# The projection of a fused Strassen kernel: where the 1x1 mixing, the sum y + z, the adapter and x + bias are done

## The chip, the core and the metric

The kernel runs on one core of a Trainium2 chip. The metric is the device time of one execution in microseconds, and a profile of one execution gives each instruction of the five engines: TensorE (PE, with its weight loads PEld), VectorE (DVE), ScalarE (ACT), GpSimd (POOL) and SyncE (SP). A name with a q, as ACTq, is an engine's sequencer, which issues DMAs.

## What is computed

Two layers stand behind each other, for N = 32 samples of 128 channels and 2048 places. `c = conv(x) + ctx` is a grouped convolution with a context row. The projection and its adapter, the part that matters here, make

```
y  = x + c @ kernel + bias + (lora A, B of the sample's batch, and a shared pair)
z  = agg_w @ y + agg_b          # 1x1 mixing over channels, weights mixed per sample
out = y + z + gate(z) * (attention of z over 512 slots, through two small matrices)
```

`kernel` is 2048 x 2048, `agg_w` 128 x 128 for each sample. The last line is `attend`, which reads z and y + z from DRAM.

## The kernel before

Three stages run one after another: `convolve` writes c, `project` makes z and y + z, `attend` the rest. All products are made of float32 numbers split in a high part (rounded, by ScalarE) and a low part (the difference, by VectorE): high x high, high x low and low x high. A low half is thus the fruit of a high half, and TensorE takes both.

`project` does Strassen's scheme over the two halves of rows and columns, seven products in place of eight. It walks 64 steps: pass q = 0 to 3 over HN = 16 pairs of samples, `t = 16 q + m`. A step takes a sample and half of its columns (HALF = 1024). Passes 0 to 2 have two products a step, pass 3 has one. A product is two windows of 24 matmuls (units k, four chunks of 128 rows), so a step has windows j = 0 to 3, or 0 and 1 in pass 3. For each window ScalarE makes `chi` (`high`, L927) and VectorE `clo` (`low`, L1095). Beside the windows stand, in each step:

- `adapter(t)` (L1222): four matmuls of the adapter's rows `axp` with its B, `bhi` and `blo`, into banks 6 and 7; VectorE adds them to y (`y_adapter`). B is loaded for four samples at a time by `load_b` on ScalarE's queue, into `braw`, which lies over `blo`; it waits for the semaphore `lora_mm` of the step before.
- `z_of(t-1)` (L1211): six matmuls of the mixing, with `agh`, `agl`, `yh`, `yl`. It stands behind window 0. `y_high` (ScalarE) and `y_low` (VectorE, L1138 and L1139) make its operands out of y, which is whole when `y_product` (L1111) has added the last product of step t-1.
- `z_copy` (ScalarE, L979) takes z to `zo` and stores it; `z_use` (VectorE) takes statistics and adds y + z into y's own tile (L1148); `yz_store` stores it.
- `x_bias(t)` (GpSimd, L861 to L869): x + bias, and in passes 2 and 3 plus a part kept from an earlier pass. `keep`, `part_add` and `part_store` deal with such parts, `c11` and `c22`, held in DRAM.
- `mix(t)` (GpSimd, L841 to L849): sums or differences of c's halves, in place in `raw`, one or two a step, and `make_pair`, which makes sums of the kernel's quarters for the next pass.
- SyncE's loads, in the order c, adapter rows, x, parts. x goes to one of two tiles (a ring of four in pass 3) and waits for the landing of the store of y + z from that tile.

At a seam between passes (steps 15 and 16, 31 and 32, 47 and 48) the kernel's quarters are loaded anew, in four pieces of 2 MB (two at the last seam), each when its window is done (`kernel_load`, L1022), and split by `kernel_high` (L1031) and `kernel_low` (L1157). In pass 3 GpSimd also loads eight pieces of `attend`'s weights, split by `weights_high` and `weights_low` (L1163).

The order on each engine is written out by hand, in loops over t and j; semaphores do the rest. An engine works in order, so what waits holds all that is behind it.

## Time and profile before

| | us |
|---|---|
| median of 3 runs | 2630.48 |
| lowest and highest | 2625.18, 2631.6 |
| profiled execution | 2626.71 |
| its span | 2625.0 |
| of the span, projection | 405.3 to 1945.2 |
| TensorE matmul busy | 2450.4 (93%) |
| VectorE busy | 1692.4 (64%) |
| ScalarE busy | 711.9 (27%) |
| GpSimd busy | 881.7 (34%) |

Matmuls are pipelined and overlap, so a busy share near 100% can hide what a matmul costs: the count of matmuls in a stretch and its length tell more. The idle time of an engine counts only where TensorE then stands.

### The profile page before, as it was taken

The numbers are of one execution on the slowest core, as the hardware profiler recorded it, in microseconds if no ns is written. First come the engines' busy times: TensorE is split into PE (matmuls) and PEld (weight loads), VectorE is DVE, ScalarE is ACT, GpSimd is POOL, SyncE is SP. The second block draws the span as 40 slices with busy tenths as digits, with TensorE's granted clock in tenths as the row PEclk, the third lists the DMA queues.
The fourth block names the chain that finished last, engine by engine and source line by source line (L and its number), as shares of the span: only waits on it lengthen the run. The fifth ranks groups of instructions, "written<-read, shape, count | busy, mean of one in ns | idle before, by whom it ended". The sixth has DMA issues, their size and how long they took to land. (4 is left out here: it accounts for less than half of the span.)

```text
span 2625.0 us, 37639 instructions
## 1 busy us (share of the span) xinstructions
PE 2450.4 (93%) x14164; PEld 2087.8 (80%) x14164; DVE 1692.4 (64%) x2687; ACT 711.9 (27%) x1227; POOL 881.7 (34%) x498
## 2 busy tenths in 40 slices
PE   5899998999998999999899999788879999999998
PEld 2899996777776777777688888666669999999997
DVE  3578884545556676666855555567757767677666
ACT  0000002222224222122322222223224444444443
POOL 0688874333232343343434334344530000000000
PEclk9899998999999999999999999989989999999998
DMA  8777776666658777778755656776643434443442
GB/s 301 276 279 299 284 266 218 205 213 205 205 198 316 254 261 270 261 260 303 267 190 209 203 196 219 245 237 206 213 152 137 159 144 160 160 160 144 154 166 112
DMA packets 171931, 571.37 MB, mean 218 GB/s; under 512 B 27912, under 2 KB 50960, under 8 KB 148096
## 3 DMA queue, kind: packets, MB, share of 16 engines
q1 hardware_dynamic: 82208, 262.43, 29.4%
q10 hardware_dynamic: 68768, 215.02, 21.5%
q0 software_dynamic: 20832, 92.25, 10.7%
q8 instruction: 81, 1.33, 0.2%
...
## 5 line engine op out<-in xcount | busy, mean ns | idle before, releaser
L1264 PE MATMUL bank<-k1h,proj_chi 128*128 128x512 f32 x1024 | 408.6, 399 | 26.3 <-DVE proj_clo L1095 26.3
L1264 PE MATMUL bank<-k1l,proj_chi 128*128 128x512 f32 x1024 | 408.2, 399 | 0.0
L1095 DVE TENSOR_TENSOR proj_clo<-raw,proj_chi 128x512 fp32r<-128x512 f32 x224 | 226.2, 1010 | 262.1 <-ACT proj_chi L927 262.0
L1111 DVE TENSOR_TENSOR proj_yo<-proj_yo,bank 128x512 f32<-128x512 f32 x320 | 205.1, 682 | 255.5 <-PE bank L1264 178.6
L927 ACT ACTIVATE proj_chi<-raw 128x512 fp32r<-128x512 f32 x224 | 141.0, 630 | 788.5 <-PE bank L1264 747.8
L1264 PE MATMUL bank<-k1h,proj_clo 128*128 128x512 f32 x1024 | 324.8, 398 | 0.0
L1264 PE MATMUL bank<-k2h,proj_chi 128*128 128x512 f32 x768 | 303.6, 395 | 4.4 <-DVE proj_clo L1095 4.4
L1264 PE MATMUL bank<-k2l,proj_chi 128*128 128x512 f32 x768 | 303.6, 395 | 0.0
L449 POOL TENSOR_TENSOR conv_e<-xb 128x1024 f32<-128x1024 f32 x128 | 260.9, 2073 | 113.4 <-POOLq L79 80.6
L1264 PEld LDWEIGHTS bank<-k1h,proj_chi 128*128 128x128 f32 x1024 | 195.1, 190 | 75.6 <-issue 15.5
L461 PE MATMUL bank<-taps,conv_e 128*128 128x128 f32 x2048 | 238.4, 278 | 5.9 <-POOL conv_e L449 5.9
L1264 PE MATMUL bank<-k2h,proj_clo 128*128 128x512 f32 x768 | 242.6, 397 | 0.0
L461 PEld LDWEIGHTS bank<-taps,conv_e 128*128 128x128 f32 x2048 | 232.5, 193 | 11.2 <-POOL conv_e L449 6.2
L1264 PEld LDWEIGHTS bank<-k1l,proj_chi 128*128 128x128 f32 x1024 | 194.8, 190 | 47.7
L1264 PEld LDWEIGHTS bank<-k1h,proj_clo 128*128 128x128 f32 x1024 | 194.5, 190 | 47.1
L1419 PE MATMUL bank<-wh,zh 128*128 128x288 f32 x1024 | 227.8, 304 | 0.6 <-DVE zl L1614 0.6
L1392 POOL DMA_DIRECT2D att_yz<-scr_yz x30 | 15.8, 528 | 611.1 <-DMA out<-att_yz 611.1
L1419 PE MATMUL bank<-wh,zl 128*128 128x288 f32 x1024 | 220.4, 297 | 0.0
L1419 PE MATMUL bank<-wl,zh 128*128 128x288 f32 x1024 | 220.0, 297 | 0.0
L861 POOL TENSOR_TENSOR proj_yo<-proj_yo,proj_bias 128x1024 f32<-128x1024 f32 x32 | 79.5, 2486 | 343.3 <-DMA proj_yo<-in_x 343.3
L1264 PEld LDWEIGHTS bank<-k2h,proj_chi 128*128 128x128 f32 x768 | 144.6, 188 | 40.1 <-DVE k2l L1157 5.2
L1264 PEld LDWEIGHTS bank<-k2l,proj_chi 128*128 128x128 f32 x768 | 144.6, 188 | 35.7
...
## 6 DMA issues: line engine op xcount, KB each, us to landing
...
scr_c<-proj_part ACTq DMA_DIRECT2D x80, 512.0 KB, 6.1
...
scr_z<-proj_zo ACTq DMA_DIRECT2D x64, 512.0 KB, 3.2
proj_part<-scr_c SPq DMA_DIRECT2D x64, 512.0 KB, 4.5
...
```

Source lines behind the costliest of these rows:

```text
L449: pool.tensor_tensor(ein[i][:, :, :], tap(n, lhs), tap(n, rhs), op).then_inc(e_pool, 1)
L461: mm = pe.matmul(bank[:, g * P:(g + 1) * P], lhs[:, g, P * jc:P * (jc + 1)], taps[:, tap_of, g, :], start=True, stop=True)
L861: pool.tensor_tensor(y[:, :], y[:, :], bias[:, :], ALU.add).then_inc(biased, 1)
L927: act.activation(chi[:, slot:slot + UC, :], craw[t % 2][:, src:src + UC, :], ACT.Copy).then_inc(c_hi, 1)
L1095: dve.tensor_tensor(clo[:, s, :], craw[t % 2][:, src:src + UC, :], chi[:, s, :].bitcast(F32), ALU.subtract).then_inc(c_lo, 1)
L1111: add = dve.tensor_tensor(out[:, s], out[:, s], ps[banks + h][:, :], op)
L1264: mm = pe.matmul(ps[base + h][:, :], lhs[:, UC * (k % 2) + i, :], rhs[:, kc, h * BANK:(h + 1) * BANK], start=(kc == 0 and lhs is chi and r ...
L1392: pool.dma_start(yz[u][:, :], scr["yz"][2 * i + u]).then_inc(yz_in[u], 16)
L1419: mm = pe.matmul(u_ps[h][:, 0:HW], lhs[:, k, :], w[:, k, h * HW:(h + 1) * HW], start=(k == 0 and lhs is zh and w is wh), stop=(k == KC - 1 ...
```

## The change

The mixing `z_of(t-1)` moves from behind window 0 to behind window 1, the copy of z and the sum y + z from window 1 to window 2 (in pass 3 into window 0 of the step after). y + z is written over the low part `yl` up to step 46, so that `y_low` waits for the store of it and the load of x for the sum alone. In passes 2 and 3 the adapter accumulates onto the banks of a product, in pass 2 behind window 2. `x_bias` moves from GpSimd to VectorE, word for word. c is loaded two steps ahead, ahead of x.

```diff
+        yl_at = -(-nc.sbuf_base // 32) * 32
         yl = at.sb("yl", [P, HALF], F32R)
+        yz = nc.alloc_sbuf_tensor_at("proj_yz", [P, HALF], F32, offset=yl_at)
...
+        TAIL = 3 * HN - 1
...
             def load_x(t):
-                if uses > 1:
-                    sp.wait_ge(yz_st[i], 16 * (uses - 1))
+                if t < 3 * HN + 3 and i < 2 and uses > 1:
+                    sp.wait_ge(yz_out, t - (2 if t < 3 * HN else 4) + 1)
+                elif t >= 3 * HN + 3:
+                    sp.wait_ge(y_st[i], 16 * y_stores(t - 4))
...
             for t in range(STEPS_T):
+                if 2 * HN <= t + 1 < 3 * HN:
+                    load_other(t + 1)
                 if more:
-                    load_c(t + 1)
                     load_rows(t + 1)
                 if q == 1:
                     load_part(t, 1)
+                if t + 2 < STEPS_T:
+                    load_c(t + 2)
                 if more:
                     load_x(t + 1)
...
                     if j == 0 and t:
+                        if t > TAIL + 1:
+                            z_copy(t - 2)
+                            load_mix(t)
                         y_high(t - 1)
                         if t - 1 < HN:
                             keep(t - 1, 1)
-                    if j == 1 and t:
-                        z_copy(t - 1)
-                        if t + 1 < STEPS_T:
-                            load_mix(t + 1)
+                    if j == 1:
                         if HN <= t - 1 < 2 * HN:
                             part_store(t - 1, 1)
-                    if j == 1 and (t + 1) % SPB == 0 and t + 1 < STEPS_T:
-                        load_b(t + 1)
-                    if j == min(2, last_window):
+                        if (t + 1) % SPB == 0 and t + 1 < STEPS_T:
+                            load_b(t + 1)
+                    if j == 2:
+                        if q == 0:
+                            keep(t, 0)
+                        else:
+                            part_store(t, 0)
                         if t:
-                            yz_store(t - 1)
+                            z_copy(t - 1)
+                            load_mix(t + 1)
+                    if j == last_window:
                         if t + 1 < STEPS_T:
                             rows_high(t + 1)
-                        if q == 0:
-                            keep(t, 0)
-                        elif q < 3:
-                            part_store(t, 0)
+                        if q < 3 and t:
+                            yz_store(t - 1)
+                        elif t > TAIL + 1:
+                            yz_store(t - 2)
...
             def y_low(t):
                 dve.wait_ge(y_hi, t + 1)
+                dve.wait_ge(yz_st, 16 * min(t, TAIL))
...
-                dve.tensor_tensor(y_tile(t)[:, :], y_tile(t)[:, :], zo[:, :], ALU.add).then_inc(yz_out, 1)
+                out = yz if t < TAIL else y_tile(t)
+                dve.tensor_tensor(out[:, :], y_tile(t)[:, :], zo[:, :], ALU.add).then_inc(yz_out, 1)
...
                         y_low(t - 1)
                         if HN <= t - 1 < 2 * HN:
                             part_add(t - 1, 1)
-                    if j == 1:
+                        if t > TAIL + 1:
+                            z_use(t - 2)
+                    if j == 0:
+                        x_bias(t)
+                    if j == 1 and t < 2 * HN:
                         y_adapter(t)
+                    if j == 2:
+                        y_product(t, 0)
+                        if q:
+                            part_add(t, 0)
                         if t:
                             z_use(t - 1)
...
             def adapter(t):
-                if t:
+                alone = t < 2 * HN
+                base = 6 if alone else 2 * first_pair(t, len(sources[t // HN]) - 1)
+                if alone and t:
                     pe.wait_ge(y_lora, t)
...
-                    if j == 0:
-                        if t:
-                            z_of(t - 1)
+                    if j == (2 if q == 2 else 0):
                         adapter(t)
+                    if j == 1 and t:
+                        z_of(t - 1)
```

Three pieces show how the instructions then stand. The first is ScalarE's order in pass 2, around the load of a new B (`proj_braw`) at a step such as 35; `proj_chi` is a high half, `proj_zo` the copy of z. Before:

```order
L927 ACTIVATE proj_chi<-raw 128x512
L979 ACTIVATE proj_zo<-bank,proj_zb 128x512 x2
L983 DMA scr_z<-proj_zo 128x1024
L944 DMA proj_ag<-scr_agg 128x128
L945 DMA proj_zb<-scr_aggb 128x1
L935 DMA proj_braw<-scr_lb 32x1024
L936 DMA proj_braw<-in_lbS 32x1024
L935 DMA proj_braw<-scr_lb 32x1024
L936 DMA proj_braw<-in_lbS 32x1024
L927 ACTIVATE proj_chi<-raw 128x512
```

And now, on the same engine and at the same place:

```order
L923 ACTIVATE proj_chi<-raw 128x512
L931 DMA proj_braw<-scr_lb 32x1024
L932 DMA proj_braw<-in_lbS 32x1024
L931 DMA proj_braw<-scr_lb 32x1024
L932 DMA proj_braw<-in_lbS 32x1024
L923 ACTIVATE proj_chi<-raw 128x512
L1008 DMA scr_c<-proj_part 128x1024
L975 ACTIVATE proj_zo<-bank,proj_zb 128x512 x2
L979 DMA scr_z<-proj_zo 128x1024
```

The copy of z has moved behind the next high half; the four loads of B stay between two high halves.

The second is TensorE's order around the adapter (`proj_axp`) in pass 2; `k2h` and `k2l` belong to windows 2 and 3. Before, it stood behind the mixing (`proj_agh`, `proj_agl`) and ahead of window 1:

```order
L1211 MATMUL bank<-proj_yl,proj_agh 128x512
L1211 MATMUL bank<-proj_yh,proj_agl 128x512 x2
L1222 MATMUL bank<-proj_bhi,proj_axp 128x512
L1222 MATMUL bank<-proj_blo,proj_axp 128x512
L1222 MATMUL bank<-proj_bhi,proj_axp 128x512
L1222 MATMUL bank<-proj_blo,proj_axp 128x512
L1264 MATMUL bank<-k1h,proj_chi 128x512
```

Now, in the same pass:

```order
L1305 MATMUL bank<-k2h,proj_clo 128x512 x2
L1263 MATMUL bank<-proj_bhi,proj_axp 128x512
L1263 MATMUL bank<-proj_blo,proj_axp 128x512
L1263 MATMUL bank<-proj_bhi,proj_axp 128x512
L1263 MATMUL bank<-proj_blo,proj_axp 128x512
L1305 MATMUL bank<-k2h,proj_chi 128x512
```

It has moved by two windows, to the place between windows 2 and 3.

The third is VectorE's order in one step of pass 3; `proj_other` and `proj_yo` are y's tiles, `wl` a weight piece. Before:

```order
L1111 TENSOR_TENSOR proj_yo<-proj_yo,bank 128x512 x2
L1095 TENSOR_TENSOR proj_clo<-raw,proj_chi 128x512
L1138 TENSOR_TENSOR proj_agl<-proj_ag,proj_agh 128x128
L1139 TENSOR_TENSOR proj_yl<-proj_yo,proj_yh 128x1024
L1095 TENSOR_TENSOR proj_clo<-raw,proj_chi 128x512
L1111 TENSOR_TENSOR proj_other<-proj_other,bank 128x512 x2
L1147 BN_STATS st_all<-proj_zo 128x6 x2
L1148 TENSOR_TENSOR proj_yo<-proj_yo,proj_zo 128x1024
L1101 TENSOR_TENSOR proj_axp<-proj_axr,proj_axp 64x128
L1163 TENSOR_TENSOR wl<-wraw,wh 128x1152
```

Now, a step of the same pass:

```order
L1118 TENSOR_TENSOR proj_yo<-proj_yo,bank 128x512 x2
L1102 TENSOR_TENSOR proj_clo<-raw,proj_chi 128x512
L1170 TENSOR_TENSOR proj_agl<-proj_ag,proj_agh 128x128
L1171 TENSOR_TENSOR proj_yl<-proj_yo,proj_yh 128x1024
L1179 BN_STATS st_all<-proj_zo 128x6 x2
L1181 TENSOR_TENSOR proj_yo<-proj_yo,proj_zo 128x1024
L1133 TENSOR_TENSOR proj_other<-proj_other,proj_bias 128x1024
L1139 TENSOR_TENSOR proj_other<-proj_other,proj_part 128x1024
L1102 TENSOR_TENSOR proj_clo<-raw,proj_chi 128x512
L1108 TENSOR_TENSOR proj_axp<-proj_axr,proj_axp 64x128
L1196 TENSOR_TENSOR wl<-wraw,wh 128x1152
```

The adapter's addition is gone, the two x sums have come, and they and the statistics and sum y + z stand ahead of the second low half.

## Rows read from the trace of the kernel before

**Rows 1.** Stretches: length, then busy us (count) of PE, PEld, DVE, ACT, POOL; clock, DMA, GB/s.
```profile
405.30:802.90 397.60, 375.37 (x1585) 298.65 (x1586) 213.84 (x238) 109.93 (x193) 140.09 (x91) 0.99 0.63 209
802.90:868.40 65.50, 56.15 (x213) 43.76 (x212) 47.76 (x51) 29.62 (x41) 20.84 (x14) 0.90 0.85 309
868.40:1216.60 348.20, 347.65 (x1485) 277.82 (x1484) 225.02 (x283) 76.89 (x129) 125.60 (x83) 1.00 0.76 263
1216.60:1283.70 67.10, 52.90 (x213) 41.07 (x212) 58.47 (x58) 27.43 (x37) 30.59 (x12) 0.95 0.88 324
1283.70:1629.80 346.10, 346.08 (x1485) 278.67 (x1486) 190.36 (x255) 76.09 (x127) 136.73 (x57) 1.00 0.59 200
1629.80:1673.20 43.40, 40.21 (x165) 31.80 (x164) 27.93 (x34) 17.47 (x24) 13.19 (x7) 0.96 0.75 260
1673.20:1922.40 249.20, 206.02 (x814) 161.28 (x813) 172.14 (x183) 65.15 (x108) 124.07 (x52) 0.92 0.64 220
1922.40:1945.20 22.80, 16.53 (x65) 12.49 (x63) 12.17 (x16) 6.64 (x9) 0.00 (x0) 0.91 0.13 52
```

**Rows 2.** TensorE's waits (total, times, longest) in the stage, then in steps 49 to 62.
```profile
PE bank L1211 <- DVE proj_yl L1139: 80.9, 35, 7.6
...
PE bank L1211 <- DVE proj_yl L1139: 40.2, 14, 7.6
```

**Rows 3.** Timeline of a pass 0 step: start, length, instruction [idle before <-releaser].
```profile
668.99 2.82 DVE L1095 TENSOR_TENSOR proj_clo<-raw,proj_chi 128x512 fp32r<-128x512 f32 x1
671.72 2.47 DVE L1138 TENSOR_TENSOR proj_agl<-proj_ag,proj_agh 128x128 fp32r<-128x128 f32 x1
...
668.84 2.41 POOL L841 TENSOR_TENSOR raw<-raw 128x1024 f32<-128x1024 f32 x1 [1.35 <-DMA raw<-scr_ct]
...
675.48 0.47 PE L1211 MATMUL bank<-proj_yh,proj_agh 128*128 128x512 f32 x1 [2.13 <-DVE proj_yl L1139]
```

**Rows 4.** VectorE lines: count, shortest/median/longest ns, first and last start.
```profile
L1095 DVE TENSOR_TENSOR proj_clo<-raw,proj_chi x224: 676/693/3248, 404.6 to 1923.8; 128x512 fp32r<-128x512 f32 x112
...
L1138 DVE TENSOR_TENSOR proj_agl<-proj_ag,proj_agh x64: 277/293/4559, 433.8 to 1940.7; 128x128 fp32r<-128x128 f32 x64
...
L1148 DVE TENSOR_TENSOR proj_yo<-proj_yo,proj_zo x56: 1201/2152/4043, 440.6 to 1919.4; 128x1024 f32<-128x1024 f32 x56
...
L1163 DVE TENSOR_TENSOR wl<-wraw,wh x8: 1351/1358/3525, 1740.0 to 1937.0; 128x1152 fp32r<-128x1152 f32 x8
```

**Rows 5.** SyncE's queue: its longest wait in the stage (total, times, longest).
```profile
SPq L761 <- DMA scr_yz<-proj_yo: 752.8, 48, 34.9
```

**Rows 6.** DMA issues: KB each, median us to landing, in pass 1, then the second seam.
```profile
scr_yz<-proj_yo ACTq DMA_DIRECT2D x14, 512.0 KB, 6.4
...
k2raw<-scr_kpair ACTq DMA_DIRECT2D x2, 2048.0 KB, 17.6
```

**Rows 7.** Timelines of step 35 (first and last B load), and z's copy in pass 0.
```profile
1343.50 0.51 ACTq L935 DMA_DIRECT2D proj_braw<-scr_lb  x1
...
1344.98 0.44 ACTq L936 DMA_DIRECT2D proj_braw<-in_lbS  x1
...
1352.61 0.63 ACT L927 ACTIVATE proj_chi<-raw 128x512 fp32r<-128x512 f32 x1 [3.65 <-PE bank L1264]
...
1349.47 1.28 DVE L1111 TENSOR_TENSOR proj_part<-proj_part,bank 128x512 f32<-128x512 f32 x2
...
677.23 1.26 ACT L979 ACTIVATE proj_zo<-bank,proj_zb 128x512 f32<-128x512 f32 x2 [3.15 <-PE bank L1211]
```

**Rows 8.** A window's 24 matmuls behind a wait: length, PE and PEld busy, clock, DMA.
```profile
1694.35:1701.72 7.37, 7.37 (x24) 5.56 (x24) 0.77 0.66 229
```

**Rows 9.** Timeline of pass 3, steps 49 and 50.
```profile
1692.04 2.16 DVE L1095 TENSOR_TENSOR proj_clo<-raw,proj_chi 128x512 fp32r<-128x512 f32 x1 [10.53 <-ACT proj_chi L927]
...
1694.35 0.47 PE L1264 MATMUL bank<-k1h,proj_chi 128*128 128x512 f32 x1 [3.03 <-DVE proj_clo L1095]
```

**Rows 10.** Timeline of VectorE at the second seam, behind the kernel's last load.
```profile
1270.79 4.62 DVE L1157 TENSOR_TENSOR k2l<-k2raw,k2h 128x1024 fp32r<-128x1024 f32 x4
```

91 lines of the change are left out of this document (51 added, 40 removed).

## Prediction

> **What bounds the kernel now.** I read the views in this order: busy time by stretch, to see which stage loses TensorE time; the waits of TensorE in that stage, to see on what; one step of each kind in order of time, to see why the awaited thing is late.
>
> [rows 1] cuts the projection (405.3 to 1945.2 us of the span) at its seams. The stretch 1283.7 to 1629.8 holds the 14 steps 33 to 46 of pass 2 and shows a busy TensorE: 346.1 us for 14 x 106 matmuls, so 24.72 us a step and 0.2333 us a matmul. That is the floor. A step of pass 3 has 58 matmuls and a floor of 13.53 us. All 6016 matmuls of the stage make 1403.5 us; it lasts 1539.9, so 136.4 us are lost. By stretch, length less matmuls x 0.2333 (1584, 212, 1484, 212, 1484, 164, 812 and 64 by the code): steps 0 to 14 lose 28.0, the seam at 15 and 16 16.0, steps 17 to 30 2.0, the seam at 31 and 32 17.6, steps 33 to 46 nothing, the seam at 47 and 48 5.1, steps 49 to 62 59.8, the end 7.9. Convolution and attention are not touched and keep their 1085 us.
>
> What TensorE waits for is `yl`, the low part of the 1x1 mixing's operand: 80.9 us in 35 waits, 40.2 of them in steps 49 to 62 [rows 2]. [rows 3] shows why in pass 0: `yl` stands on VectorE behind `y_product` and a low half of c, and GpSimd's two sums of the step lie across them. The low half takes 2.82 and `agl` 2.47 us where 0.69 and 0.29 are the lengths without a neighbour [rows 3, 4], and TensorE stands 2.13 us.
>
> **Mixing one window later.** `z_of(t-1)` moves behind window 1, so `yl` has 5.6 us more (24 matmuls), plus 0.93 of the adapter. In pass 0 it came 2 to 3 us late, so the wait goes, with 3 us to spare. What is late next? The copy of z moves to window 2 and the sum y + z with it. Counted from the step's start, the mixing ends at 13.5, the copy (behind the store of a part) at 18, the statistics and the sum on VectorE at 20.7. The next low half of c must be there at 24.7. It fits in passes 0 and 1, with 2.4 us of a GpSimd sum in the way too. Steps 0 to 14: 28.0 becomes 2.4 (1.4 of it the cold start, which stays), steps 17 to 30 stay at 2.0.
>
> **y + z over `yl`.** Now `yz` lies where `yl` was. `y_low` of the next step waits for the landing of the store, but the x load waits only for the sum, no longer for the store: SyncE stood 752.8 us on that [rows 5], with c's load queued behind it. The store takes 6.4 us to land in pass 1 [rows 6]; issued at 20.8 it lands 2.5 us into the next step, just when `yl` wants to be written. Behind that waiting `y_low` stand x + bias and a low half of c, which have 6 us. I cost it at nothing.
>
> **x + bias on VectorE.** It takes 32 GpSimd sums of passes 0 and 1 and 64 of passes 2 and 3 off GpSimd. The trace has no such sum on VectorE. The nearest row is y + z, the same shape from two SBUF tiles: 1.20 us undisturbed, 2.15 in the middle, 4.04 at most, with GpSimd beside it [rows 4]. In passes 0 to 2 VectorE has the room, so nothing.
>
> In pass 3 the account is tight. Per step on VectorE: `y_product` 1.28, two low halves 1.4, statistics 1.3, four ops of 1024 columns (`yl`, y + z, two x sums) 4.8, small ones 0.6; 9.4 us, and 1.36 more in the 8 weight pieces [rows 4]. One GpSimd sum (2.4) still lies across it: 11.8 to 13.2 us against 13.53. It fits, barely. The serial path is as tight: end of mixing, copy 1.26, three issues 1.4 on ScalarE [rows 7], `yh` and `agh` 1.4 there (an estimate: the copy's rate over 1152 columns), then `yl` 1.5, y + z with statistics 2.4, the x sums 2.4, a low half 0.7, with GpSimd's 2.4: 13.5. Stalls of 0 to 2.4 a step are the bounds; I take 0.4, since GpSimd's sum will often fall elsewhere.
>
> For this a rule of the Trainium skill speaks against the change. In [rows 3] GpSimd's sum runs from 668.84 to 671.25 and VectorE's low half, begun at 668.99, ends only at 671.81. The Trainium skill ("SBUF — State Buffer", Who interferes with whom) says a VectorE instruction with two SBUF inputs contends with a GpSimd one that reads SBUF, an exclusive lock in which the second blocks. The trace agrees. By it x + bias moves onto the engine that loses; taken for every step of pass 3 it is the first rival.
>
> **Prefetch of c by two steps.** In pass 3 TensorE's wait begins at GpSimd's difference, late because c was loaded late: VectorE idles 10.53 us at 1692 for a high half [rows 9]. With `load_c(t+2)` ahead of `load_x(t+1)`, and x released by the sum or a ring of four, all loads run a step ahead. Steps 49 to 62 keep: 14 x 0.4 = 5.6; three steps (51, 55, 59) with a new adapter B, whose landing ScalarE awaits in a two-window step, 1.5 each = 4.5; 3 for a start behind a seam. 13 in place of 59.8.
>
> **The adapter onto a product.** It drops VectorE's two additions in passes 2 and 3. But in pass 2 it moves behind window 2, and `load_b(t+1)` stays in window 1 of ScalarE with its wait for that adapter, as it must, since `braw` is `blo`'s storage. Queued behind it on ScalarE is the high half for window 3 (the first order piece above shows it). So at steps 35, 39 and 43, from the adapter's end: four issues 1.92 (1343.50 to 1345.42), high half 0.63, low half 0.69 [rows 4, 7], hand-offs 0.4 (an estimate): TensorE stands 3.6 us. Then the chain of window 2 is late too: from window 3's start `y_product` and `part_add` 2.5, issue 0.3, copy 1.3, issues 1.4, with y + z until 6.5, low half 0.7: 7.2 against a window of 5.6, so 1.6 more. The clock follows: after 3.03 us idle the next 24 matmuls took 7.37 us at a mean granted clock of 0.77, so partly at 1.2 GHz, the lower of its two levels [rows 8, 9], against 5.60; I add 1.6. 6.8 x 3 = 20 us, in a stretch that lost nothing; bounds 1.6 x 3 = 5 (if only the second piece shows) and 24.
>
> **The seams.** The last quarter of the kernel halves takes 17.6 us to land [rows 6], and VectorE makes its four lows behind y + z, until 1275.41 [rows 10], with window 3's low half after them. In the changed order these lows come in window 1, ahead of y + z, and with TensorE not held at the mixing the second load starts 4 to 6 us sooner. But the DMA engines are full there (309 and 324 GB/s as means [rows 1]), so I take half: 16.0 to 8, 17.6 to 10, bounds 5 and 17 each. At 47 and 48 `load_b` holds back the second load from 11.5 to 22 us of the step. Parts, copy, four highs and the low half follow, so window 0 of step 48 starts 5 us late; with window 3's 3.6 and the clock: 11 in place of 5.1, bounds 6 and 14.
>
> **The end.** Window 1, the last mixing and its store remain in line: 7.9 to 6.6.
>
> **Sum.** 2.4 + 8 + 2 + 10 + 20 + 11 + 13 + 6.6 = 73 us lost against 136.4: 63.4 saved. The profiled execution took 2626.71 (span 2625.0 and 1.7 around it), so 2563. The median of the three runs, 2630.48, is 3.8 higher, within their own spread of 6.4.
>
> **Rivals.**
> First, VectorE becomes the bound in pass 3: every step meets one GpSimd sum on the path at its whole 2.4 us. Then 14 x 2.4 = 34 in place of the 13: 2584. For it: y + z's median of 2.15. Against: GpSimd has one sum a step left, where it had three.
> Second, the stall of `load_b` shows only its second piece, and pass 3 runs at its floor but for 5: 2563 - 15 - 8 = 2540. For it: passes 1 and 2 run at the floor today under heavier loads. Against: an in-order ScalarE.
> Third, the change doesn't release pass 3: x or parts arrive late for VectorE as they did for GpSimd, and those steps keep their 59.8: 2563 + 47 = 2610. Against: the loads are issued a step ahead.
> Fourth, slower: `y_low` waits for the landing of the y + z store and holds `yl`, x + bias and the low halves of passes 0 to 2. `yl` is needed 10.6 us into the next step (1.5 before the mixing at 12.1), the store goes out at 20.8 of 24.7, so it decides from a landing of 14.5 us; at 17 it costs 2.5 x 46 = 115 us: 2678. For it: in the seams, where the queues are full, a load of 2 MB takes 17.6 us to land [rows 6]. Against: 6.4 for this store in pass 1.
>
> **How the numbers follow.** Forecast 0.58 (2553 to 2576), first rival 0.17, second 0.16, third 0.06, fourth 0.03. The likeliest is 2563. The range reaches from the second rival, 2540 less 2, to the first, 2584 plus 4: 2538 to 2588, leaving out the third and fourth and some of the edges. Faster by over 0.3% (8 us, about what a measurement can tell from no change) 0.94, within 0.02, slower 0.04.
>
> **What would show it.** Right: no wait of the mixing for `yl` in passes 0 to 2; a TensorE gap of 3 to 4 us ahead of window 3 in steps 35, 39, 43, 47, put down to a low half of c, with ScalarE's four B issues ahead of it; steps of 14 us in pass 3; y + z and x sums on VectorE of 1.2 to 3.6 us. Wrong: GpSimd or SyncE still waiting for the store of y + z in passes 0 to 2, steps of 16 us or more in pass 3, or steps 33 to 46 at 24.72 throughout, which would take 20 us off.

## The result, and the profile after

The changed kernel takes 2593.6 us (median of 4 runs, 2586.2 to 2598.7) against 2629.4 for the kernel before on the same chip: a ratio of 0.9864, interval 0.9836 to 0.9891. It is faster, by 36 us where the prediction had 63, and 2593.6 lies 5.6 us above the predicted range. The profiled execution is the fastest of the four, 2586.24 us with a span of 2584.6; it stands 23 us above the predicted 2563, and the median 7.4 more.

The page of the changed kernel, busy time by engine:

```profile
span 2584.6 us, 37608 instructions
...
PE 2441.9 (94%) x14164; PEld 2086.1 (81%) x14164; DVE 1737.2 (67%) x2719; ACT 711.2 (28%) x1227; POOL 655.9 (25%) x402
```

VectorE has taken over 45 us and GpSimd lost 226. The same cuts as in [rows 1] (length, then busy us and count of PE, PEld, DVE, ACT and POOL, granted clock, DMA share, GB/s):

```profile
405.50:778.10 372.60, 371.19 (x1584) 298.21 (x1585) 229.47 (x253) 110.21 (x194) 113.80 (x75) 1.00 0.66 223
778.10:842.90 64.80, 54.70 (x213) 42.41 (x212) 51.62 (x53) 29.87 (x42) 14.15 (x12) 0.92 0.81 311
842.90:1189.80 346.90, 346.32 (x1485) 278.57 (x1486) 230.98 (x298) 76.25 (x129) 95.26 (x70) 1.00 0.79 267
1189.80:1262.00 72.20, 54.87 (x213) 42.75 (x212) 53.81 (x58) 26.61 (x35) 14.11 (x7) 0.86 0.74 276
1262.00:1623.60 361.60, 351.38 (x1485) 281.26 (x1484) 220.08 (x255) 76.22 (x129) 79.88 (x28) 0.99 0.56 196
1623.60:1675.90 52.30, 42.16 (x166) 33.16 (x165) 33.02 (x39) 16.90 (x24) 7.10 (x5) 0.90 0.68 240
1675.90:1883.20 207.30, 196.35 (x814) 156.00 (x813) 160.39 (x179) 65.49 (x107) 41.05 (x21) 0.97 0.78 250
1883.20:1904.50 21.30, 16.53 (x65) 12.49 (x63) 14.26 (x18) 7.28 (x10) 0.00 (x0) 0.89 0.20 77
```

Length less matmuls x 0.2333 us, as in the prediction, gives what TensorE loses in each stretch (here from the unrounded starts):

| steps | before | forecast | after |
|---|---|---|---|
| 0 to 14 | 28.0 | 2.4 | 3.1 |
| first seam, 15 and 16 | 16.0 | 8 | 15.4 |
| 17 to 30 | 2.0 | 2.0 | 0.6 |
| second seam, 31 and 32 | 17.6 | 10 | 22.8 |
| 33 to 46 | 0 | 20 | 15.4 |
| last seam, 47 and 48 | 5.1 | 11 | 14.0 |
| 49 to 62 | 59.8 | 13 | 17.9 |
| end | 7.9 | 6.6 | 6.4 |
| sum | 136.4 | 73 | 95.5 |

The two large terms, pass 0 and pass 3, came as forecast within 5 us; 95.5 in place of 73 (the sum of the unrounded losses) leaves 22.5 us missing: the three seams make 23.2 of them, pass 3 adds 4.9, pass 2 gives 4.6 back. TensorE's waits in the stage (total, times, longest):

```profile
PE bank L1305 <- DVE proj_clo L1102: 67.9, 24, 13.0
PE bank L1249 <- DVE proj_yl L1171: 9.5, 2, 4.7
```

Where 35 waits for `yl` stood [rows 2], two are left, one at the second seam, one at the end. What TensorE waits for now is the low half of c, in 24 places: the start of the stage (the longest), the steps with a new B, the seams, and four of 0.4 to 0.6 us in passes 0 and 1. y + z has become short, as GpSimd's sums seldom lie across it (count, shortest, median and longest ns), against a median of 2152 in [rows 4]:

```profile
L1181 DVE TENSOR_TENSOR proj_yz<-proj_yo,proj_zo x47: 1205/1207/3468, 449.1 to 1651.5; 128x1024 f32<-128x1024 f32 x47
```

**Pass 2, step 35** (start, length, instruction, idle time before and its releaser). The order of events is the forecast's: B's four loads go out when the adapter is done, and only then come the high half and the low half for window 3.

```profile
1330.71 0.32 ACTq L931 DMA_DIRECT2D proj_braw<-scr_lb  x1
...
1332.01 0.44 ACTq L932 DMA_DIRECT2D proj_braw<-in_lbS  x1
1332.56 0.63 ACT L923 ACTIVATE proj_chi<-raw 128x512 fp32r<-128x512 f32 x1 [14.65 <-issue]
1333.22 0.69 DVE L1102 TENSOR_TENSOR proj_clo<-raw,proj_chi 128x512 fp32r<-128x512 f32 x1 [10.47 <-ACT proj_chi L923]
...
1333.96 0.79 PE L1305 MATMUL bank<-k2h,proj_chi 128*128 128x512 f32 x1 [3.29 <-DVE proj_clo L1102]
```

That window, by stretch:

```profile
1333.96:1341.26 7.30, 7.15 (x24) 5.42 (x25) 5.47 (x9) 2.97 (x6) 0.00 (x0) 0.81 0.82 293
```

Behind the 3.29 us of standing it takes 7.3 us, in place of 5.6, at a mean granted clock of 0.81, so partly at 1.2 GHz, the lower of its two levels; a step loses 5.1: 3.4 by the wait, 1.7 by the slower clock. The second piece, 1.6 us more in the next step, did not come: steps 36, 40 and 44 run at the floor.

**Pass 3, step 56.** Ten of the 14 steps take 13.50 us, the floor. The loss sits in 52, 56, 60 and 61 (3.9, 6.6, 5.1, 2.5): the steps with a new B and the one behind. ScalarE waits for B's landing with the next high half, the copy of z and `yh` queued behind it:

```profile
1768.99 0.45 ACTq L932 DMA_DIRECT2D proj_braw<-in_lbS  x1
...
1778.43 1.06 ACT L955 ACTIVATE proj_bhi<-proj_braw 128x1024 fp32r<-128x1024 f32 x1 [8.58 <-DMA proj_braw<-in_lbS]
```

**The seams.** ScalarE's issues and splits of the second kernel load at the second seam (step 31 starts at 1189.8), and the same in the kernel before (there it starts at 1216.6):

```profile
1202.21 0.39 ACTq L1021 DMA_DIRECT2D k1raw<-scr_kpair  x1
...
1212.65 6.65 ACTq L985 DMA_DIRECT2D scr_yz<-proj_yz  x1
1221.49 1.06 ACT L1030 ACTIVATE k1h<-k1raw 128x1024 fp32r<-128x1024 f32 x1 [6.83 <-DMA k1raw<-scr_kpair]
```

```profile
1233.00 0.39 ACTq L1022 DMA_DIRECT2D k1raw<-scr_kpair  x1
...
1248.12 1.06 ACT L1031 ACTIVATE k1h<-k1raw 128x1024 fp32r<-128x1024 f32 x1 [0.72 <-DMA k1raw<-scr_kpair]
```

The load goes out at 12.4 us of the step where it went at 16.4, as forecast 4 us sooner, and lands at 31.7 where it landed at 31.5. Nothing was gained: from its issue to its landing the DMA engines were busy throughout (share 1.01, 367 GB/s), as they were before (1.04, 373). With half the bytes it lands at 23.3 (half_kernel below). What they moved from 778 to 829 us, the first seam, in 40 slices:

```profile
GB/s 78 0 0 193 219 90 206 398 414 424 386 180 299 392 434 405 418 398 411 411 408 408 418 431 410 394 421 421 411 408 416 413 415 421 411 411 414 424 415 132
```

From the 14th slice to the last landing each moves 392 to 434 GB/s. The Trainium skill ("Perfetto Trace Analysis", Roofline) gives some 435 GB/s for the 16 DMA engines together; the trace agrees with it as a ceiling.

The second seam's first stall comes before that second load has landed, at the start of step 32:

```profile
1208.85 2.41 POOL L864 TENSOR_TENSOR raw<-raw,proj_other 128x1024 f32<-128x1024 f32 x1 [8.60 <-DMA proj_other<-scr_ct]
1208.88 3.47 DVE L1181 TENSOR_TENSOR proj_yz<-proj_yo,proj_zo 128x1024 f32<-128x1024 f32 x1
1211.24 3.39 POOL L865 TENSOR_TENSOR raw<-raw,proj_other 128x1024 f32<-128x1024 f32 x1
1212.27 6.84 DVE L1190 TENSOR_TENSOR k1l<-k1raw,k1h 128x1024 fp32r<-128x1024 f32 x4
...
1219.86 0.76 PE L1305 MATMUL bank<-k1h,proj_chi 128*128 128x512 f32 x1 [5.24 <-DVE proj_clo L1102]
```

Two GpSimd sums lie across y + z and the lows of the kernel's first quarter, and the low half of c stands behind both. The sums are late since their operand `other` is loaded only when the last pair of kernel quarters is summed, in this same step. Without that pair (pairs_away below) the lows take 4.63 us and TensorE's wait is 0.91. At the first seam the lows of the first two quarters take 6.78 and 6.61 us, with GpSimd's sums across them too, and TensorE waits 3.89 and 3.86 us for the low halves behind them. The prediction's terms for the seams hold no such sum.

Later in step 32 VectorE and TensorE meet a wait that the prediction had priced at nothing:

```profile
1236.00 0.29 DVE L1170 TENSOR_TENSOR proj_agl<-proj_ag,proj_agh 128x128 fp32r<-128x128 f32 x1 [6.99 <-DMA scr_yz<-proj_yz]
1236.21 3.39 DVE L1171 TENSOR_TENSOR proj_yl<-proj_yo,proj_yh 128x1024 fp32r<-128x1024 f32 x1
...
1239.75 0.76 PE L1249 MATMUL bank<-proj_yh,proj_agh 128*128 128x512 f32 x1 [4.75 <-DVE proj_yl L1171]
...
1243.11 4.62 DVE L1190 TENSOR_TENSOR k2l<-k2raw,k2h 128x1024 fp32r<-128x1024 f32 x4
...
1248.48 0.76 PE L1305 MATMUL bank<-k2h,proj_chi 128*128 128x512 f32 x1 [5.84 <-DVE proj_clo L1102]
```

`y_low` stands 7.0 us for the store of y + z over which `yl` lies, and behind it stand a part's sum, x + bias and the kernel's third quarter, whose load had landed at 1234.6. At the first seam `y_low` waits 2.7 us for its store, and TensorE doesn't wait for `yl`.

### The profile page after: what moved, and what is told of

The parts are those of the page before. It is cut to its first block and busy times, and to the rows that moved or that the text cites. A ratio compares the mean times of both kernels' runs of the same rounds, so it can differ in the third digit from the quotient of the medians.

```text
span 2584.6 us, 37608 instructions
## 1 busy us (share of the span) xinstructions
PE 2441.9 (94%) x14164; PEld 2086.1 (81%) x14164; DVE 1737.2 (67%) x2719; ACT 711.2 (28%) x1227; POOL 655.9 (25%) x402
## 5 line engine op out<-in xcount | busy, mean ns | idle before, releaser
L1102 DVE TENSOR_TENSOR proj_clo<-raw,proj_chi 128x512 fp32r<-128x512 f32 x224 | 240.0, 1071 | 239.1 <-ACT proj_chi L923 237.3
L1118 DVE TENSOR_TENSOR proj_yo<-proj_yo,bank 128x512 f32<-128x512 f32 x272 | 173.9, 681 | 75.8 <-PE bank L1305 75.2
L1305 PEld LDWEIGHTS bank<-k2h,proj_chi 128*128 128x128 f32 x768 | 146.2, 190 | 57.6 <-DVE proj_clo L1102 14.9
L1305 PEld LDWEIGHTS bank<-k2h,proj_clo 128*128 128x128 f32 x768 | 145.6, 190 | 35.6
L1433 POOL DMA_DIRECT2D att_yz<-scr_yz x30 | 15.8, 528 | 610.8 <-DMA out<-att_yz 610.8
```

What stands on the lines that cost most here:

```text
L1102: dve.tensor_tensor(clo[:, s, :], craw[t % 2][:, src:src + UC, :], chi[:, s, :].bitcast(F32), ALU.subtract).then_inc(c_lo, 1)
L1118: add = dve.tensor_tensor(out[:, s], out[:, s], ps[banks + h][:, :], op)
L1305: mm = pe.matmul(ps[base + h][:, :], lhs[:, UC * (k % 2) + i, :], rhs[:, kc, h * BANK:(h + 1) * BANK], start=(kc == 0 and lhs is chi and r ...
```

## The experiments

Each run is timed against the kernel before in five rounds. The losses are those of its profiled execution, reckoned as above; passes 0 and 1 outside the seams vary by some 5 us between executions of the same code there, when two GpSimd sums fall across y + z and a low half. Steps 49 to 62 vary by some 10: b_late2 and b_late2b leave that pass as it is in the changed kernel, and lose 20.9 and 10.8 there.

| run | median us | ratio (interval) | 0-14 | 15,16 | 17-30 | 31,32 | 33-46 | 47,48 | 49-62 |
|---|---|---|---|---|---|---|---|---|---|
| changed | 2593.6 | 0.9864 (0.9836 to 0.9891) | 3.1 | 15.4 | 0.6 | 22.8 | 15.4 | 14.0 | 17.9 |
| z_early | 2659.5 | 1.0102 (1.0077 to 1.0127) | 21.4 | 20.1 | 29.8 | 22.3 | 20.9 | 17.7 | 28.9 |
| x_pool | 2588.6 | 0.9850 (0.9835 to 0.9865) | 2.2 | 15.6 | 6.4 | 20.2 | 17.1 | 19.6 | 11.5 |
| c_one | 2591.6 | 0.9866 (0.9848 to 0.9883) | 2.1 | 19.0 | 13.8 | 25.4 | 16.4 | 13.9 | 4.1 |
| b_late2 | 2593.5 | 0.9859 (0.9837 to 0.9881) | 5.1 | 15.3 | 1.2 | 23.2 | 20.3 | 10.3 | 20.9 |
| b_late2b | 2573.0 | 0.9801 (0.9786 to 0.9817) | 4.5 | 15.3 | 1.6 | 22.8 | -0.4 | 12.8 | 10.8 |
| b_late3 | 2577.8 | 0.9794 (0.9774 to 0.9813) | 6.4 | 19.4 | 3.8 | 23.6 | 15.6 | 14.4 | 6.1 |
| yz_first | 2584.5 | 0.9825 (0.9799 to 0.9850) | 6.5 | 16.2 | 2.0 | 18.9 | 16.2 | 13.7 | 15.2 |
| half_kernel | 2583.9 | 0.9811 (0.9790 to 0.9832) | 3.6 | 14.8 | 4.4 | 16.7 | 16.3 | 14.3 | 18.4 |
| seam_order | 2596.6 | 0.9886 (0.9870 to 0.9902) | 5.5 | 20.2 | 1.4 | 27.2 | 15.8 | 12.3 | 17.1 |
| pairs_away | 2585.8 | 0.9841 (0.9820 to 0.9861) | 5.5 | 13.3 | 1.2 | 20.5 | 16.2 | 13.4 | 16.3 |
| best_a | 2556.0 | 0.9708 (0.9686 to 0.9729) | 6.4 | 18.3 | 2.9 | 19.2 | -0.4 | 5.9 | 12.5 |
| best_b | 2571.8 | 0.9775 (0.9754 to 0.9797) | 7.5 | 15.4 | 5.2 | 19.1 | -0.2 | 14.2 | 9.8 |
| best_c | 2555.6 | 0.9719 (0.9699 to 0.9740) | 4.4 | 11.9 | 0.6 | 13.5 | 1.6 | 15.9 | 7.3 |
| half_order | 2541.7 | 0.9675 (0.9657 to 0.9693) | 7.6 | 12.7 | 1.2 | 15.9 | -0.4 | 4.5 | 7.8 |
| best_d | 2540.2 | 0.9674 (0.9658 to 0.9691) | 4.4 | 11.5 | 1.7 | 13.5 | -0.3 | 4.7 | 4.0 |
| best_e | 2538.1 | 0.9663 (0.9645 to 0.9680) | 8.5 | 11.7 | 2.2 | 13.8 | -0.3 | 4.1 | -0.4 |
| best_f | 2543.1 | 0.9670 (0.9645 to 0.9695) | 5.6 | 11.6 | 1.9 | 15.3 | -0.4 | 5.9 | 1.6 |
| half_f | 2536.4 | 0.9651 (0.9625 to 0.9676) | 4.7 | 10.3 | 1.5 | 14.9 | -0.4 | 4.3 | 3.3 |

### Which part carries the gain: z_early, x_pool, c_one

z_early puts the mixing back behind window 0:

```diff
+                    if j == 0 and t:
+                        z_of(t - 1)
                     if j == (2 if q == 2 else 0):
                         adapter(t)
-                    if j == 1 and t:
-                        z_of(t - 1)
```

> Changed kernel, but the mixing z_of(t-1) stands behind window 0 again, ahead of the adapter; the copy of z, y + z and all else stay as changed. Theory (the mixing's later place carries the gain, in pass 0 and in pass 3): steps 0 to 14 lose 15 to 30 in place of 3, steps 49 to 62 35 to 60 in place of 17.9; 2625 to 2650. Rival (in pass 3 something else freed it): steps 0 to 14 as above, 49 to 62 within 5 of 17.9: 2605 to 2620.

Its TensorE waits:

```profile
PE bank L1305 <- DVE proj_clo L1102: 76.7, 28, 12.8
PE bank L1249 <- DVE proj_yl L1171: 60.4, 31, 12.4
```

The waits for `yl` are back, and the kernel is slower than before by 1.0%, above both expected ranges. All else in the change, without the later mixing, costs more than it gives. Pass 0 behaves as expected. Pass 3 stands between theory and rival, 28.9, far from the 59.8 of before: the mixing is not the only thing that frees it. Pass 1, which I had not named, loses most, 29.8.

x_pool has x + bias back on GpSimd (the function moved word for word, with the engine's name changed), c_one c loaded one step ahead:

```diff
-            load_c(1)
             for t in range(STEPS_T):
+                if more:
+                    load_c(t + 1)
...
-                if t + 2 < STEPS_T:
-                    load_c(t + 2)
```

> Changed kernel, but x + bias (and plus a part) is back on GpSimd, at its old place in GpSimd's order. Theory 1 (in pass 3 taking two of three sums off GpSimd is part of the gain, since each sum lies 2.4 us across VectorE's work): steps 49 to 62 lose 30 to 45 in place of 17.9, and passes 0 and 1 lose 3 to 6 more: 2608 to 2625. Theory 2 (the prefetch of c alone frees pass 3): steps 49 to 62 within 4 of 17.9, and the second seam loses 2 to 3 less, since x + bias no longer stands ahead of the kernel's third quarter: about 2592.

> Changed kernel, but c is loaded one step ahead, as the first load of SyncE's step, and no longer two steps ahead behind the adapter rows. Theory 1 (the two-step prefetch frees pass 3): steps 49 to 62 lose 45 or more in place of 17.9, in the other passes nothing: 2620 or above. Theory 2 (SyncE's queue is freed by x waiting for the sum, no longer for the store's landing, and one step ahead is then enough): steps 49 to 62 within 5 of 17.9: about 2594. For the seams: if c's extra load in the full queues is a part of their loss, they lose 2 to 3 less each; if not, within 1.

Neither differs from the changed kernel in time. x + bias on VectorE gains nothing that shows: x_pool loses 6 less in steps 49 to 62, within their spread, and 6 more in pass 1. The prefetch moves loss from pass 1 (13.8 without it) to pass 3 (4.1 without it), and does not free pass 3 at all, against the prediction and both theories. The seams lose 3.6 and 2.6 more without it, where I had expected less or no change. None of the three parts put back brought back the 59.8 of pass 3. The adapter's place on a product and the later copy of z and y + z were not put back; which part or combination freed the pass stays open.

### The load of a new B: b_late2, b_late2b, b_late3

b_late2 issues the B loads of pass 2 in window 3, where the adapter is long done, and makes B's halves in window 0 of the next step:

```diff
-                        if (t + 1) % SPB == 0 and t + 1 < STEPS_T:
+                        if q != 2 and (t + 1) % SPB == 0 and t + 1 < STEPS_T:
                             load_b(t + 1)
...
+                    if j == 3 and q == 2 and (t + 1) % SPB == 0:
+                        load_b(t + 1)
                     if j == last_window:
+                        if q == 2:
+                            yz_store(t - 1)
```

> Changed kernel, but in pass 2 the four loads of a new B are issued in window 3 of the step, behind the high half of the next step's first window, and for steps 36, 40 and 44 B's own high and low half are made in window 0 of that step. Theory (ScalarE's queue waits for the adapter with window 3's high half behind it): steps 35, 39 and 43 go from 5.1 lost each to 0, and at the last seam, where the second kernel load stands behind the same wait, 14.0 becomes 5 to 7; together 22 to 24 us, about 2571. Rival 1 (TensorE's gap behind the adapter comes from the adapter itself, its bank or its operands): steps 35, 39 and 43 keep 5. Rival 2 (the stall only moves on): B now lands so late that steps 36, 40 and 44 lose 2 to 3 each: about 2580.

Steps 35, 39 and 43 lose nothing now, so the queue was the cause; but 36, 40 and 44 lose 7.0, 6.4 and 7.2. The stall has moved on, as in rival 2, though not for the reason given there. VectorE in step 36 of b_late2 (starts at 1338.9):

```profile
1346.27 0.29 DVE L1183 TENSOR_TENSOR proj_agl<-proj_ag,proj_agh 128x128 fp32r<-128x128 f32 x1 [5.31 <-DMA scr_yz<-proj_yz]
...
1347.62 3.42 DVE L1146 TENSOR_TENSOR proj_yo<-proj_yo,proj_bias 128x1024 f32<-128x1024 f32 x1
```

It is `y_low` waiting for the store of y + z, which I had put behind the four B loads: it landed 7.3 us into the step. The last seam falls to 10.3, not to the 5 to 7 expected. b_late2b exchanges the two:

```diff
-                    if j == 3 and q == 2 and (t + 1) % SPB == 0:
-                        load_b(t + 1)
                     if j == last_window:
                         if q == 2:
                             yz_store(t - 1)
+                            if (t + 1) % SPB == 0:
+                                load_b(t + 1)
```

> As b_late2 (loads of a new B in window 3 of pass 2, its halves in window 0 of the next step), but the store of y + z is issued ahead of the four B loads, no longer behind them. Theory (in b_late2 the store landed 7.3 us into the step after, y_low stood 5.3 us for it, and x + bias and two low halves behind it: the stall of y_low on the store, not B): the store lands 1 to 3 us into the step, steps 36, 40 and 44 lose under 1 each in place of 6.4 to 7.2, steps 35, 39 and 43 nothing, 33 to 46 under 3 in place of 15.4 in the changed kernel, the last seam 8 to 10 in place of 14.0: about 2576. Rival (B's landing 5 us into the step and its halves on ScalarE and VectorE are what stalls): steps 36, 40 and 44 still lose 3 or more: about 2585.

Steps 33 to 46 of b_late2b, by stretch:

```profile
1262.00:1610.40 348.40, 348.40 (x1497) 280.70 (x1496) 221.88 (x258) 78.75 (x131) 80.59 (x28) 1.00 0.60 205
```

TensorE does not stop in these 348 us. As expected, 2573 for 2576. The last seam kept 12.8 where I expected 8 to 10: 3.7 of it is the adapter of step 48 waiting for its B (not 5.4, as the expectation of best_a has it), and 5.2 the next low half, behind kernel lows that VectorE makes after B's.

b_late3 does the like in pass 3: B's halves in window 0 of steps 52, 56 and 60, no longer at the end of the step before.

```diff
                             load_mix(t)
+                        if q == 3 and t in LATE:
+                            b_high(t)
                         y_high(t - 1)
```

> Changed kernel, but for steps 52, 56 and 60 of pass 3 B's high and low half are made in window 0 of that step, behind the first high half and the copy of z, and no longer at the end of the step before. Theory (ScalarE stands 8.6 us for the landing of B, with the next high half, the copy of z and yh behind it): steps 52 to 61 lose 2 to 4 in place of 18.1; what stays is under 1 a step, where B lands later than window 0 ends; about 2579. Rival (VectorE's work in a step of pass 3 has no slack, so any step with B's low half and a weight piece runs over): the loss stays at 10 or more, 2588 or above.

Steps 52, 56 and 60 lose 4.3 and the pass 6.1, in place of 17.9 and below all that the unchanged pass 3 lost, a little above my 2 to 4, and the time falls to 2577.8 (the profiled execution, 2583.9, is the slowest of five): the theory holds. The wait is for the landing, and what stood behind it on ScalarE was the price.

### The seams: yz_first, half_kernel, seam_order, pairs_away

yz_first puts the store of y + z ahead of the third kernel load in steps 15 and 31:

```diff
+                    if m == HN - 1 and q < 2 and j == 3:
+                        yz_store(t - 1)
                     if m == HN - 1 and q < 3 and j:
                         kernel_load(q, j - 1)
```

> Changed kernel, but in steps 15 and 31 the store of y + z is issued ahead of the third kernel load, no longer behind it. Theory (loads and stores of ScalarE's queue land in the order of issue, and y_low waits for the store, with x + bias and the kernel's low parts behind it): the store lands near 33 of the seam in place of 43 and 46 us, the third load 1 to 1.5 later, VectorE's 7.0 us of waiting at the second seam goes, and that seam loses 15 to 17 in place of 22.8, the first 14 to 15.5 in place of 15.4; about 2586. Rival (the DMA engines are full and the third load is the bound): the third load's delay eats it, both seams within 2 us of now, 2594.

VectorE and TensorE at its second seam:

```profile
1233.89 0.29 DVE L1172 TENSOR_TENSOR proj_agl<-proj_ag,proj_agh 128x128 fp32r<-128x128 f32 x1 [0.52 <-ACT proj_yh L965]
...
1242.08 5.88 DVE L1192 TENSOR_TENSOR k2l<-k2raw,k2h 128x1024 fp32r<-128x1024 f32 x4 [3.17 <-ACT k2h L1030]
...
1248.71 0.77 PE L1307 MATMUL bank<-k2h,proj_chi 128*128 128x512 f32 x1 [7.96 <-DVE proj_clo L1104]
```

The wait of 7.0 us is gone: the store lands at 38.0 of the seam in place of 46.1, the third load at 46.4 in place of 44.8. The Trainium skill ("DMA: Bandwidth & Descriptors", Queues, rings and completion order) says that each DMA engine takes the descriptors of one queue in ring order; the trace agrees, with the store 1.3 us behind the load issued ahead of it in the changed kernel. The second seam loses 3.9 less; then the third load's landing holds VectorE. The first seam, 16.2 for 15.4, gains nothing, against the theory. The mechanism is shown at the second, half its size was given back to the next wait, and the time, 2584.5, overlaps the changed kernel's interval.

half_kernel brings half of each kernel quarter and splits it twice, so that the other half is left out of the products (10 MB of loads at the seams in place of 20, not 12 of 24 as the expectation says); pairs_away takes the pair sums out of steps 15, 16 and 31:

```diff
-                s = slice(UC * part_of, UC * (part_of + 1))
+                s = slice(UC * part_of, UC * part_of + UC // 2)
                 act.dma_start((k2raw if slot else k1raw)[:, s, :], ...
```

```diff
+        pair_steps = sorted([t for t in range(31) if t not in (15, 16)] + [3, 7, 11])
...
-                if t < 4 * KH:
-                    load_pair(t)
+                mine = [i for i in range(4 * KH) if pair_steps[i] == t]
+                if mine:
+                    load_pair(mine[0])
```

> Changed kernel, but at the seams each kernel load brings two of its four chunks only, and the splits read those two twice: 12 MB and not 24 less by half, the same instructions on every engine; what it computes is not the reference's. Theory (the DMA engines are full for 40 us of a seam, so the landings set its length): the second load lands near 22 us of the seam in place of 31, the third near 30 in place of 42 to 45, the fourth near 40 in place of 50; the two seams lose together 8 to 16 in place of 38.2, and the last seam 2 to 4 less than 14.0: about 2566. Rival (the order on ScalarE and VectorE sets it, with kernel halves behind other work): the two seams still lose 25 or more together: 2582 or above.

> Changed kernel with no pair of kernel quarters summed in steps 15, 16 and 31, all else as changed: 3 MB less through the first seam, in the order of the changed kernel. Theory 1 (bytes alone limit the first seam): it loses 9 to 11 in place of 15.4. Theory 2 (bytes and the order on ScalarE and VectorE limit it at nearly the same length, so that either alone gives little): 13 to 15, and 2585 to 2592.

With half the bytes the four loads of the second seam land at 11.6, 23.3, 35.3 and 39.8 us in place of 18.2, 31.7, 44.8 and 51.1. Yet the two seams lose 31.5 in place of 38.2, and my 8 to 16 is missed by far. TensorE and VectorE of half_kernel:

```profile
1239.98 4.62 DVE L1192 TENSOR_TENSOR k2l<-k2raw,k2h 128x1024 fp32r<-128x1024 f32 x4
...
1245.35 0.77 PE L1307 MATMUL bank<-k2h,proj_chi 128*128 128x512 f32 x1 [7.11 <-DVE proj_clo L1103]
```

The third quarter has landed at 1229.1 and is split from 1240.0, behind `y_low`, a part and x + bias. So bytes alone are not it. pairs_away says the same of the first seam: 13.3, within the 13 to 15 of theory 2. At the second seam it shows what GpSimd's sums cost. With the pair of step 31 gone they come 12 us sooner in the step, and the first quarter's lows are free of them:

```profile
1208.68 4.63 DVE L1192 TENSOR_TENSOR k1l<-k1raw,k1h 128x1024 fp32r<-128x1024 f32 x4
```

Step 31 loses 1.0 in place of 5.4; step 32 gives 2.1 of that back.

seam_order is yz_first with the kernel's halves in another order (first quarter ahead of the copy of z, the second in window 0, the third in window 1, the fourth in window 2 behind the copy of z):

```diff
+                        if m == HN - 1:
+                            kernel_high(q, 0)
                         if t:
                             z_copy(t - 1)
                             load_mix(t + 1)
+                        if m == 0 and q:
+                            kernel_high(q - 1, 3)
```

> As yz_first, and the kernel's halves stand elsewhere in the order of ScalarE and VectorE at the seams: the first quarter's ahead of the copy of z and of y + z in window 2, the second quarter's in window 0 of the next step behind the last product's sum and window 1's low half and ahead of y_low, the third in window 1, the fourth in window 2. Theory (a good part of the seams' loss is the order on VectorE: kernel halves that have landed stand behind y + z, y_low and x + bias, and low halves behind kernel halves that have not): the seams at 15 and 31 lose together 26 to 29 in place of 35.1 in yz_first and 38.2 in the changed kernel: about 2577. Rival (the landings of the four loads set the length): together 33 or more: 2584.

The theory failed, 47.4 for 26 to 29. The fourth quarter landed at 51.7 of the second seam and was split from 63.7, since the copy of z ahead of it waits for sums that stand behind the third quarter: a new stall of my own making.

### Together: best_a, best_b, best_c, best_d, best_e

best_a joins b_late2b, yz_first and late halves of B, with the adapter behind window 1 where B is new in pass 3; best_b adds another order at all three seams, best_c the pairs' move.

```diff
-                    if j == (2 if q == 2 else 0):
+                    if j == (2 if q == 2 else 1 if q == 3 and t in LATE else 0):
                         adapter(t)
```

```diff
+                    if m == 0 and q and j in (1, 2):
+                        kernel_high(q - 1, 1 + j)
...
-                        if t:
+                        if m == HN - 1:
+                            kernel_high(q, 0)
+                        elif t:
                             z_copy(t - 1)
                             load_mix(t + 1)
+                    if j == 3 and m == HN - 1:
+                        z_copy(t - 1)
+                        load_mix(t + 1)
```

> The three edits together: the B loads of pass 2 as in b_late2b, the store of y + z as in yz_first, and at every new B from step 36 to 60 its halves made in window 0 of that step, behind yh and x + bias; in steps 48, 52, 56 and 60 the adapter stands behind window 1. Theory (the stalls are separate and add up): steps 33 to 46 lose under 1, the last seam 6 to 8 (in b_late2b 5.4 of its 12.8 were the adapter waiting for B), steps 49 to 62 2 to 5, the two seams 35: about 2554. Rival (they hand on to each other, since what TensorE gains brings it sooner to the same landings): 2565 or more.

> best_a with another order at the seams: the kernel's first quarter ahead of the copy of z and of y + z, which move to window 3, the second quarter's halves behind window 1's low half and x + bias and ahead of y_low, the third behind window 2's, the fourth behind window 3's low half and ahead of what waits for window 1; the third load behind the store of y + z. Theory (in seam_order the gain was eaten by the fourth quarter standing behind the copy of z, 63.7 where it had landed at 51.7): first and second seam lose together 26 to 29 in place of 35: about 8 below best_a. Rival (the landings at 31, 43 to 46 and 50 to 52 us set the length whatever the order): 33 or more, within 2 of best_a.

> best_b with no pair of kernel quarters summed in steps 15, 16 and 31 (three other steps make two), which takes 3 MB of loads and stores from the first seam and none or little from the second. Theory (the DMA engines are full at 410 GB/s there): the fourth load of the first seam lands 6 to 7 us sooner than 50, and that seam loses 5 to 7 less than in best_b; the second the same. Rival (order, not bytes): less than 2.

best_a gives 2556.0, 37.6 below the changed kernel: the stalls add up, but for 8 us more than expected in pass 3, where in steps 56 and 60 a GpSimd sum fell across B's low half (3.4 us for 1.2) and each lost 5. best_b's order gains 3 at the first two seams, not 8, costs 8 at the last, and takes 16 us longer in all. best_c takes 9 off the first two seams: 3.5 at the first, where I had expected 5 to 7, and 5.6 at the second, where I had expected none. Bytes are only a part of it. The pair of step 31 is gone too; the loads there land 2 to 3.5 us sooner, and GpSimd's sums no longer lie across the first quarter's lows, in best_b and then in best_c:

```profile
1221.31 8.62 DVE L1212 TENSOR_TENSOR k1l<-k1raw,k1h 128x1024 fp32r<-128x1024 f32 x4 [3.19 <-ACT k1h L1034]
```

```profile
1205.05 4.63 DVE L1214 TENSOR_TENSOR k1l<-k1raw,k1h 128x1024 fp32r<-128x1024 f32 x4 [1.51 <-ACT k1h L1036]
```

Of the 5.6, 3.9 are step 31's: in best_b TensorE waits 3.8 us for the low half of c behind those lows, in best_c it doesn't wait there.

best_d is best_c with the last seam as in best_a and B's low half ahead of x + bias; best_e loads c one step ahead in pass 3:

```diff
+                    if j == 0 and q == 3 and m and t in LATE:
+                        b_low(t)
                     if j == 0 and (m or q in (0, 3)):
                         x_bias(t)
```

```diff
+                if t + 1 > 3 * HN + 1 and more:
+                    load_c(t + 1)
...
-                if t + 2 < STEPS_T:
+                if t + 2 <= 3 * HN + 1:
                     load_c(t + 2)
```

> best_c with the last seam in the order of best_a, and B's low half ahead of x + bias in steps 52, 56 and 60. Theory: the last seam loses 5 to 7 in place of 15.9, since in best_c the first window of step 48 waited 13 us for kernel halves behind the landing of B; steps 49 to 62 3 to 6 in place of 7.3; 2541 to 2546. Rival (the last seam is held by its loads whatever the order): 2553 or more.

> best_d with c one step ahead in pass 3 only, as the first load of SyncE's step. Theory (in c_one steps 49 to 62 lost 4.1 in place of 17.9, because B's loads landed without c's two loads in the same stretch): 3 to 5 us below best_d. Rival (c_one's pass 3 was no better for that reason, and best_d has no such loss left): within 2 of best_d.

Both come out as expected in their stretches, or a few tenths below; between the two the time does not differ beyond the intervals. Steps 49 to 62 of best_e:

```profile
1645.50:1834.50 189.00, 189.00 (x813) 152.44 (x812) 152.20 (x178) 65.97 (x107) 38.83 (x21) 1.00 0.81 269
```

812 matmuls in 189.0 us are the floor, 0.2328 each. best_e, 2538.1 us and 0.9663, beats both kernels.

### What is left at the seams: half_order, best_f, half_f

half_order is best_d with half of each kernel load; best_f is best_e, and half_f half_order, with x + bias behind the second quarter's low halves:

```diff
                     if m == 0 and 0 < q < 3 and j == 0:
-                        x_bias(t)
                         kernel_low(q - 1, 1)
```

> best_c's order at the first two seams, no pairs there, and half of each kernel load as in half_kernel; what it computes is not the reference's. Theory 2 (two limits, landings and order, each holding when the other is lifted: 38.2 changed, 31.5 with half the bytes, 34.5 with the order alone in best_b): with both lifted the two seams lose together 6 to 13. Rival (a third limit, the time of the splits themselves on ScalarE and VectorE): 20 or more.

> best_e with x + bias behind the second quarter's low halves in steps 16 and 32 (it waited 3.4 to 4.9 us there for x, whose load waits for y + z, with kernel halves behind it that had landed). Theory (at whole bytes the third and fourth landing, 42 to 43 and 47 to 49 us, set the rest): window 1 starts 4 to 5 us sooner, window 2 as before; the two seams lose 23 to 25.5 in place of 25.5, 2535 to 2539. Rival (the order is still the limit): 17 to 20, about 2531.

> half_order with the same edit: half of each kernel load, x + bias behind the second quarter's low halves; what it computes is not the reference's. Theory (half_order was held by my own order, x + bias waiting for x ahead of the kernel's halves, so with landings at 20, 36 to 39 and 41 us the order was the only limit there): the two seams lose 18 to 22 in place of 28.6. Rival (x + bias is not it; the splits' own time or the landing of the third load, 36 to 39, is): 25 or more.

half_order's 28.6 misses my 6 to 13. Its VectorE waits in step 16 for x, whose load waits for the y + z that I had moved back, with kernel halves behind it that landed at 19.9 us of the seam:

```profile
815.18 1.23 DVE L1156 TENSOR_TENSOR proj_yo<-proj_yo,proj_bias 128x1024 f32<-128x1024 f32 x1 [4.89 <-DMA proj_yo<-in_x]
```

With that step moved, half_f still loses 25.2 and best_f 26.9 (best_e 25.5): both theories missed by a little, the rival of half_f holds. In half_f from the start of step 32's window 0 on:

```profile
1209.60:1240.00 30.40, 20.25 (x68) 15.46 (x67) 28.83 (x28) 15.33 (x18) 5.37 (x2) 0.84 0.59 216
```

VectorE is busy for 28.83 of 30.40 us; 4.4 of them are GpSimd's sums across a low half and the third quarter's lows (2.91 and 6.82 us for 0.69 and 4.62). So at the seams several limits stand close together: landings, the order of what waits on ScalarE and VectorE, GpSimd's sums across VectorE, and VectorE's own work. Lifting one gave 3 to 7 us of 38, all but the last together 13. Of these 13, 9.4 are the whole loss of steps 15 and 31 (4.0 and 5.4 in the changed kernel): the first quarter's lows ahead of y + z free step 15 (best_b), the pair's move step 31 (best_c). Steps 16 and 32 still lose 10.3 and 14.9 of their 11.3 and 17.4. That VectorE's work is what is left there is read from this row; no run took that work away, so it is not shown.

## Why the prediction was right and wrong

**Right.** Without the mixing one window later the rest of the change loses (z_early), pass 0 fell to 3.1, y + z and the x sums take 1.2 us, and SyncE's 752.8 us of waiting for the store [rows 5] are down to 7.9; x now waits 286.7 us for the sum. The gap ahead of window 3 is 3.29 us in steps 35, 39, 43 and 47, inside the 3 to 4 named. The load of B stalls steps 35, 39 and 43 by the mechanism named (b_late2, b_late2b).

**The seams, 8 and 10 for 15.4 and 22.8.** This is the step that failed. It took half of the loss off since the second load would start 4 to 6 us sooner and the lows would come ahead of y + z. The load did start sooner, and landed when it had landed before: with the DMA engines busy throughout, the bytes set its landing. "I take half" was a choice without a row; the row was there, 17.6 us for a load that moves 2 MB beside 300 GB/s [rows 1, 6]. Of the bounds 5 and 17, the first seam came near the upper one and the second passed it. What the runs showed in its place: TensorE stands behind VectorE there, for lows that GpSimd's sums lengthen (5.24 us at the second seam, 0.91 without the last pair), for `y_low` behind the store (7.0 us, gone in yz_first) and for the third quarter's lows behind `y_low`. GpSimd's sums across VectorE's [rows 3], the ground of the first rival, were weighed for passes 0, 1 and 3 and not for the seams, where they counted.

**y + z over `yl`, costed at nothing.** The fourth rival named the mechanism, the place on VectorE and the point from which it decides, a landing 14.5 us behind the issue, and set it aside by the store's 6.4 us in pass 1 [rows 6]. In the passes `y_low` waits at most 2.9 us for the store, in eleven steps, and TensorE never. At the second seam the store took 23.3 us, as it stood behind a 2 MB load in ScalarE's queue, and yz_first shows 3.9 us for it there. The rival was priced for all 46 steps or none; in the changed kernel TensorE stood for it at the second seam alone.

**The load of B in pass 2, 20 for 15.4.** The second piece of 1.6 a step was too much: the copy of z and y + z came in time.

**The last seam, 11 for 14.0.** Named rightly: `load_b` holds the second kernel load until 21.3 us of step 47, and window 3 starts 3.3 us late. Window 0 of step 48 came 6.9 us late where the term had 5. best_a brings the seam to 5.9.

**Pass 3, 13 for 17.9.** "Three steps with a new adapter B, 1.5 each" was mis-sized: the landing takes 8.6 us there and holds ScalarE, and these steps with the one behind lose 18.1. The other terms, 0.4 a step and 3 at the start, did not come at all; VectorE kept up, so the first rival did not occur. That c's prefetch frees the pass is wrong (c_one).

**The base.** The profiled execution was the fastest of four, 7.4 below the median. The forecast was made from an execution 3.8 below its median, and had no term for the spread after. The profiled execution lies inside the predicted range, by 1.8 us; the median does not. So the number was missed by the seams and the spread together.
